# Window attention of a four-layer audio tower: query and value copies on ScalarE, the projection bias as a 65th row, a bank of its own for the input transposes, another order on TensorE

**Profile.** How to read it: one execution, slowest core, us unless ns; L and a number is a source line. 1 busy time by engine, 2 the same in 40 slices (tenths; PEclk the granted TensorE clock), 3 DMA queues, 4 the chain that set the end, 5 groups by cost and what they waited for, 6 DMA issues and landing times. The chain is left out here.

```text
span 1044.1 us, 19103 instructions
## 1 busy us (share of the span) xinstructions
PE 786.7 (75%) x5708; PEld 645.0 (62%) x5734; DVE 807.4 (77%) x2629; ACT 563.9 (54%) x1224; POOL 112.7 (11%) x96
## 2 busy tenths in 40 slices
PE   8888536677766777665569889997688777598887
PEld 5766536676766666654337777776356556376665
DVE  5877678998898988963468888886488887677774
ACT  2555477998888898872023343333144333265553
POOL 2111000000000000000011111110145433000000
PEclk8999868888898889978579999999689988688988
DMA  4323000000000000000000000000000000000001
GB/s 138 114 66 119 6 6 4 9 6 5 5 8 6 6 5 5 6 3 0 1 1 1 1 0 0 0 0 1 1 1 0 0 1 1 1 1 0 0 0 42
DMA packets 54330, 14.89 MB, mean 14 GB/s; under 512 B 51088, under 2 KB 53264, under 8 KB 53392
## 3 DMA queue, kind: packets, MB, share of 16 engines
q1 hardware_dynamic: 54288, 14.37, 5.6%
HBM read 6.89 MB, written 1.05 MB: 8 GB/s over the span
## 5 line engine op out<-in xcount | busy, mean ns | idle before, releaser
L717 PE MATMUL psum<-QK,Qd 128*128 (+12 forms) x512 | 101.9, 358 | 54.3 <-DVE top L878 52.1
L717 PEld LDWEIGHTS psum<-QK,Qd 128*128 128x128 f32 x512 | 96.2, 236 | 65.7 <-DVE top L878 40.1
L745 PE MATMUL psum<-PT,Vm 128*128 128x128 f32 (+1 forms) x512 | 99.2, 347 | 8.9 <-issue 7.1
L1214 POOL TENSOR_TENSOR Wn<-Wn,winv 128x1024 f32<-128x1024 f32 x16 | 32.0, 2001 | 571.9 <-DVE winv L1252 571.9
L790 ACT ACTIVATE Ex<-S,top 128x256 f32<-128x256 f32 (+15 forms) x256 | 81.9, 396 | 19.9 <-DVE top L878 19.8
L878 DVE CUSTOM_DVE_ANT_0 S<-psum,causal 128x256 f32<-128x256 f32 (+15 forms) x256 | 61.5, 296 | 39.6 <-PE psum L717 34.0
L745 PEld LDWEIGHTS psum<-PT,Vm 128*128 128x128 f32 x512 | 79.3, 203 | 15.3 <-issue 9.8
L800 ACT ACTIVATE Ex<-Ex,scale 128x256 f32<-128x256 f32 (+15 forms) x256 | 78.1, 398 | 11.5 <-DVE Ex L897 11.5
L887 DVE TENSOR_TENSOR_SCAN Ex<-tables_sb,Ex 128x2176 f32<-128x2176 f32 x16 | 75.0, 4684 | 5.1 <-ACT Ex L790 5.1
L220 PE MATMUL psum<-fill_x,fill_w 128*128 128x512 bf16 x190 | 67.3, 423 | 9.8 <-PEq L179 7.4
L729 PE MATMUL psum<-W,S 128*128 128x128 f32 x384 | 58.8, 315 | 5.3 <-ACT PT L833 2.9
(11 more groups left out here) (299 smaller groups left out, 1898.8 us busy)
## 6 DMA issues: line engine op xcount, KB each, us to landing
tables_sb<-tables SPq DMA_DIRECT2D x1, 2176.0 KB, 8.5
chunks<-x_chunks SPq DMA_DIRECT2D x16, 128.5 KB, 2.1
Qd<-S SPq DMA_DIRECT2D x2, 1024.0 KB, 5.0
Vm<-S SPq DMA_DIRECT2D x2, 1024.0 KB, 4.6
Qd<-QK SPq DMA_DIRECT2D x128, 8.0 KB
W<-weights SPq DMA_DIRECT2D x1, 1842.0 KB, 12.5
Vm<-V SPq DMA_DIRECT2D x32, 32.0 KB, 2.3
out<-h_all SPq DMA_DIRECT2D x1, 1024.0 KB, 3.9
```

Of the source, the lines that this page charges most:

```text
L717: last = t_.matmul(psum[:, (u * NB + n) % 2, at:at + SPAN[j]], Qd[:, u, j].rearrange("p h q -> p (h q)"), QK[:, bass.ds(b * ROWS, SPAN[j]) ...
L745: last = t_.matmul(psum[:, 6 + u, kb * P:ROWS], vm[kb], mine, start=(h == 0 and kb == 0), stop=(h == H - 1 and kb == 0), skip_group_check= ...
```

**Starting point.**

| what | value |
|---|---|
| median of 3 runs (lowest to highest) | 1046.68 us (1044.85 to 1049.52) |
| profiled execution: its time / its span | 1046.23 us / 1044.1 us |
| TensorE matmul, busy | 786.7 us (75%) |
| VectorE, busy | 807.4 us (77%) |
| ScalarE, busy | 563.9 us (54%) |
| GpSimd, busy | 112.7 us (11%) |
| first to last score matmul of the window layer | 748.5 to 874.9 us |
| mean granted TensorE clock, whole span | 0.873 |

**Reference program.**

```python
xw = x.reshape(B, nw, WS, C)                       # B=16, nw=4, WS=64, C=64; x is the layer-normed h
qkv = jnp.einsum('bnwc,oc->bnwo', xw, w_qkv).reshape(B, nw, WS, 3, H, HD)
q, k, v = (jnp.transpose(qkv[..., i, :, :], (0, 1, 3, 2, 4)) for i in range(3))
attn = jnp.einsum('bnhqd,bnhkd->bnhqk', q, k) * SCALE + rel_bias[rel_idx]
attn = jax.nn.softmax(attn, axis=-1)
out = jnp.einsum('bnhqk,bnhkd->bnhqd', attn, v)
out = jnp.transpose(out, (0, 1, 3, 2, 4)).reshape(B, nw, WS, C)
h = h + (jnp.einsum('bnwc,oc->bnwo', out, w_proj) + b_proj)
```

**Patch.**

- The scaled query copies (two) and the value copies (four) of a sequence go from VectorE to ScalarE, behind the input copy of b+2 and ahead of the exponential of b.
- The projection's weights go into a tile `proj_w` with the bias as row 64; `OnT` has a row of ones there, and VectorE's bias add falls away.
- The transposes of the input get bank 0. The values move into the bank of the output rows, so their matmuls wait for the copy of the transposed heads of b-2.
- TensorE's order in a step becomes scores, heads' transpose, projections, attention transposes, input transposes, rows out, heads. ScalarE starts a step with the copy of the transposed heads and copies the attention ahead of the input. VectorE scales the heads last.

```diff
-            V_BANK, QK_BANK, SCORE_BANK, AT_BANK, HEAD_BANK, ROW_BANK = 0, 1, 2, 4, 6, 7
-            X_BANK, X_AT = HEAD_BANK, TT * D
+            proj_w = sb(ctx, "proj_w", [P, D])
+            X_BANK, QK_BANK, SCORE_BANK, AT_BANK, HEAD_BANK, ROW_BANK = 0, 1, 2, 4, 6, 7
+            V_AT = ROWS + TT * D
...
+                    def qkv(b, u, outputs_there):
...
                         t_.matmul(psum[:, QK_BANK, 0:ROWS], w("a_qk", P), xT[:, u], start=True, stop=True)
+                        if outputs_there:
+                            after(pe, "oT_sb", b, 3)
                         for t in range(TT):
-                            last = t_.matmul(psum[:, V_BANK, t * D:(t + 1) * D],
+                            last = t_.matmul(psum[:, ROW_BANK, V_AT + t * D:V_AT + (t + 1) * D],
...
-                    def transpose_heads(b, u):
+                    def transpose_heads(b, u, values_there):
                         after(pe, "heads_sb", b)
+                        if values_there:
+                            after(pe, "v_sb", b + 2)
...
-                                             w("a_proj", P), start=True, stop=True)
+                                             proj_w[:], start=True, stop=True)
...
                     def step(b, u, there):       # TensorE
                         if there(0):
                             scores(b, u)
-                        if there(1):
-                            qkv(b + 1, 1 - u)
                         if there(-2):
-                            transpose_heads(b - 2, u)
+                            transpose_heads(b - 2, u, there(0))
+                        if there(1):
+                            qkv(b + 1, 1 - u, there(-2))
+                        if there(-1):
+                            transpose_attention(b - 1, 1 - u)
                         if there(2):
-                            transpose_x(b + 2, u, there(-2))
-                        if there(-1):
-                            transpose_attention(b - 1, 1 - u)
+                            transpose_x(b + 2, u)
                         if there(-2):
                             rows_out(b - 2, u)
                         if there(-1):
-                            heads(b - 1, 1 - u, there(2))
+                            heads(b - 1, 1 - u)
...
+                    def keep_q(b, u):            # ScalarE, was VectorE
+                        after(act, "scores", b, 2)
+                        for odd in range(2):
+                            last = a.activation(Qw[odd * D:(odd + 1) * D, u, :, odd, :], psum[0:D, QK_BANK, 0:ROWS]
+                                                .rearrange("p (t n k) -> p t n k", t=TT, n=2)[:, :, odd, :],
+                                                ACT.Copy, scale=DK ** -0.5)
+                        last.then_inc(at["q_sb"].sem, 1)
+                    def keep_v(b, u, outputs_there):
+                        after(act, "heads", b, 2)
+                        if outputs_there:
+                            after(act, "h_added", b, 3)
...
+                                last = a.activation(Vd[half * WS:(half + 1) * WS, u, odd::2, :, mine], vals[:, :, :, mine], ACT.Copy)
...
                     def added(b, u):
-                        st = Steps(dve, row_steps, 1, b)
-                        st.link(v.tensor_tensor(seq_rows(h_all, b), seq_rows(h_all, b),
-                                                bcast(w("a_proj_b")[:, None, :], [P, TT, D]), ALU.add))
                         after(dve, "rows", b)
```

More of the change, by code:

```diff
@@ L1343, in build @@
             at = stage_signals(names)
-            sum_steps, row_steps, ready = sem("win_sum_steps"), sem("win_row_steps"), sem("win_prepared")
+            sum_steps, ready = sem("win_sum_steps"), sem("win_prepared")
             def after(engine, name, b, before=0):
@@ L1357, in _, with transpose_x @@
                     t_ = nc.tensor
-                    def transpose_x(b, u, heads_before):
+                    def transpose_x(b, u):
                         after(pe, "xn", b)
                         after(pe, "xT_sb", b, 1)
-                        if heads_before:
-                            after(pe, "heads_sb", b, 4)
                         wait_apart(pe)
                         for t in range(TT):
-                            last = t_.transpose(psum[0:D, X_BANK, X_AT + t * P:X_AT + (t + 1) * P], xn[:, u, t, :], ident)
+                            last = t_.transpose(psum[0:D, X_BANK, t * P:(t + 1) * P], xn[:, u, t, :], ident)
                         last.then_inc(at["xT"].sem, 1)
-                    def qkv(b, u):
+                    def qkv(b, u, outputs_there):
                         after(pe, "xT_sb", b)
@@ L1398, in transpose_attention, with heads @@
                         last.then_inc(at["aT"].sem, 1)
-                    def heads(b, u, rows_ahead):
+                    def heads(b, u):
                         after(pe, "aT_sb", b)
@@ L1403, in heads @@
                         after(pe, "heads_sb", b, 1)
-                        if rows_ahead:
-                            after(pe, "xT_sb", b + 3)
                         for n in range(NW):
@@ L1431, in step @@
                             scores(b, u)
+                        if there(-2):
+                            transpose_heads(b - 2, u, there(0))
                         if there(1):
-                            qkv(b + 1, 1 - u)
-                        if there(-2):
-                            transpose_heads(b - 2, u)
-                        if there(2):
-                            transpose_x(b + 2, u, there(-2))
+                            qkv(b + 1, 1 - u, there(-2))
                         if there(-1):
                             transpose_attention(b - 1, 1 - u)
+                        if there(2):
+                            transpose_x(b + 2, u)
                         if there(-2):
@@ L1442, in step @@
                         if there(-1):
-                            heads(b - 1, 1 - u, there(2))
-                    fill(V_BANK, 16)
-                    pe.wait_ge(ready, 1)
+                            heads(b - 1, 1 - u)
+                    fill(X_BANK, 16)
+                    pe.wait_ge(ready, 3)
                     pipeline(pe, step, 3, 2)
@@ L1450, in _ @@
                     a = nc.scalar
+                    def keep_q(b, u):
[9 more added lines that the diff above has]
+                            after(act, "h_added", b, 3)
+                        for odd in range(2):
+                            vals = psum[odd * WS:(odd + 1) * WS, ROW_BANK, V_AT:V_AT + TT * D].rearrange(
+                                "p (t h s d) -> p t h (s d)", t=TT, h=HP, s=2)
+                            for half in range(2):
+                                mine = slice(half * DK, (half + 1) * DK)
+                                last = a.activation(Vd[half * WS:(half + 1) * WS, u, odd::2, :, mine], vals[:, :, :, mine], ACT.Copy)
+                        last.then_inc(at["v_sb"].sem, 1)
+                    act.wait_ge(ready, 3)
                     def step(b, u, there):
+                        if there(-2):
+                            after(act, "oT", b - 2)
+                            after(act, "rows", b - 2, 2)
+                            a.activation(OnT[0:D, u], psum[0:D, ROW_BANK, 0:ROWS], ACT.Copy).then_inc(at["oT_sb"].sem, 1)
                         if there(1):
@@ L1459, in step @@
                             last.then_inc(at["k_sb"].sem, 1)
[L1460 to L1467, removed]
                         if there(-1):
@@ L1472, in step @@
                                          psum[:, AT_BANK:AT_BANK + 2, :], ACT.Copy).then_inc(at["aT_sb"].sem, 1)
+                        if there(2):
+                            after(act, "xT", b + 2)
+                            after(act, "qkv", b + 2, 2)
+                            a.activation(xT[0:D, u], psum[0:D, X_BANK, 0:ROWS], ACT.Copy).then_inc(at["xT_sb"].sem, 1)
+                        if there(1):
+                            keep_q(b + 1, 1 - u)
+                            keep_v(b + 1, 1 - u, there(-2))
                         if there(0):
@@ L1500, in _ @@
                     v.memset(Qw[:], 0.0)
+                    v.memset(proj_w[:], 0.0)
                     v.memset(Vd[:], 0.0).then_inc(ready, 1)
                     dve.wait_ge(ready, 1)
+                    v.memset(OnT[D:D + 1], 1.0).then_inc(ready, 1)
+                    v.tensor_copy(proj_w[0:D], w("a_proj"))
+                    v.tensor_copy(proj_w[D:D + 1], w("a_proj_b")[D:D + 1]).then_inc(ready, 1)
                     def normalised(b, u):
@@ L1506, in normalised @@
                         normed(dve, 1, xn[:, u], b, at["xn"].sem)
[L1508 to L1525, removed]
                     def biased(b, u):
@@ L1569, in step @@
                             sums(b - 1, 1 - u)
-                        if there(1):
-                            keep_q(b + 1, 1 - u)
-                        if there(-1):
```

(5 more changed lines are left out.)

**Forecast.** VectorE was taken to bound the window layer; afterwards TensorE's work and a 7.0 us loop hold steps at about 7.1 us. Saving 1.2 us over 15 steps gives 18 us, less 3 us for clock: 15 us, so 1031 us (1023 to 1042).

**Outcome.** New time over old: 0.9962, so close to no change.

Over 12 runs of each, the kernel took 1044.08 us (1041.33 to 1047.67) where the kernel before took 1049.22 us: a ratio of 0.9962 with a 95% interval from 0.9945 to 0.9979. It is faster by about 4 us by that ratio and by 5.1 us by the two medians, at most about 0.5%, where 15 us were forecast. The profiled execution has a span of 1045.9 us.

The account below looks back on a forecast made before the run.

Parts of the forecast that it names:

- VectorE set the pace of the window layer: Window layer: VectorE is busy 13.92 of 16.00 us, TensorE 12.99, so work taken off VectorE is on the path.
- the query copies, value copies and bias add are worth 1.72 us a step: VectorE's step: two copies of 273 ns, four of 219 ns and a 297 ns add leave, together 1.72 us.
- It had room: ScalarE in a window-layer step: its work rises from 3.8 to about 5.2 us and still has room.
- falls to 5.5 us; with the 1.1 us of gaps that stay it needs 6.6 us: VectorE's step: busy time drops from 7.2 to 5.5 us; with 1.1 us of gaps it needs 6.6 us.
- a loop closes: Window-layer step: exponential, heads' copy, value matmuls, key copy and GpSimd's two operations (1.91, 1.90 us) form a 7.0 us loop.
- about 3.2 us had been estimated: Loop's part outside GpSimd's operations: copies, value matmuls and exponential take about 3.2 us, the author's estimate.
- 7.1 us forecast: Window-layer step after the change: about 7.1 us instead of about 8.3 us, saving 1.2 us a step.
- 6.7 us: TensorE in a window-layer step: it has 6.7 us of work, so not all the removed time comes back.
- 3 us go back where scores run at the half clock: Window layer: half-clock scores take 3.62 instead of 1.96 us; two or three more such steps exposed cost 3 us.
- The rival named: Half clock on TensorE through most of the layer: step some 9.5 us, kernel about 1064 us; chance of slower 0.06.
- Its 1 us for the other matmuls: TensorE at half clock: a step's matmuls other than the scores cost about 1 us more, beside 1.66 us for scores.

Follow-up runs that it names:

- the collision put into the kernel before: Kernel before, with VectorE's normalisation of b+3 moved right behind the row tops, where GpSimd starts its subtraction; 1082.76 us, 1.0343 of before.
- the fill: Changed kernel, with GpSimd filling a spare tile in place of subtracting the row tops; 1025.98 us, 0.9782 of before.

**Why the prediction was wrong.**

The main cause: the change put VectorE's normalisation beside GpSimd's work, its multiply beside the subtraction of the row tops, and there VectorE was held until GpSimd's operation ended, 0.15 us before the multiply did. The multiply of the normalised tile took a median of 1.77 us in place of 0.29 us, and the subtraction of the mean ahead of it a mean of 0.62 us in place of 0.29 us: 1.48 + 0.33 = 1.8 us a step came back, where 1.72 us had been taken off VectorE. The kernel ran in 1044.08 us against 1049.22 us. With the normalisation alone moved to the head of VectorE's step, everything else of the change kept, it ran in 1026.87 us against 1047.60 us; with the normalisation left in place and GpSimd writing a spare tile for as long, 1.91 us, the multiply was back at 0.29 us and the kernel at 1025.98 us.

- That VectorE set the pace of the window layer, so that work taken off it is on the path: borne out as far as tested. Once it was not held, the gain was 20.7 us. How much of that is the work taken off VectorE, how much the new order on TensorE and how much the clock (the layer's 16 scores took 34.9 us together in place of 42.7 us) was not separated.
- That the query copies, value copies and bias add are worth 1.72 us a step: right in size, and ScalarE took the copies at the same 0.27 and 0.22 us each. It had room, as said.
- That VectorE's remaining work "falls to 5.5 us; with the 1.1 us of gaps that stay it needs 6.6 us": the step that failed. It took the durations of the operations that stay from the old order, though the change moves them in time. In the old order the normalisation ran while GpSimd paused (292 ns in every steady step). In the new order nothing stands between the sums and it, so its first operation starts while the key spreading ends or just before the subtraction starts, and its multiply with the subtraction under way. VectorE stayed busy for 14.35 of 16.00 us.
- That a loop closes from the exponential through the copy of the transposed heads, the value matmuls, the key copy and GpSimd's two operations to the next exponential, worth 7.0 us: right, and close in size, but the held multiply hid it. With the normalisation moved, this loop set the step: GpSimd paused for 3.04 us where about 3.2 us had been estimated, and the step was 6.80 us against 7.1 us forecast, with TensorE busy for about 6.2 us of it (43.71 of 48.00 us) and not 6.7 us. In the changed kernel another ring was longer: the end of the subtraction came back through the held multiply, then the residual add, the moments and the head scaling to TensorE. GpSimd's pause grew to 4.46 us, and from end to end of two subtractions it measured 8.27 us in a full-clock step.
- That 3 us go back where scores run at the half clock: not so. In the kernel before, the slow scores that this was taken from ran at a granted clock of 0.53 (3.62 us from 820.35 us), the quick ones at 1.00 (1.96 us from 811.98 us). With the normalisation first, scores took 1.98 us in all but the first two of 16 steps, with a granted clock of 1.00 from 784 to 832 us. In the changed kernel, too, only one steady step met the half clock (3.78 us of scores at 0.50 from 826.58 us, 0.68 over 816 to 832 us).
- The rival named, TensorE at the half clock through most of the layer, did not come. Its 1 us for the other matmuls of a step was the author's estimate; with the collision put into the kernel before, the stretch from the projections to the attention transposes took 2.31 us at a clock of 0.54 (from 803.30 us) and 1.26 us at 1.00 (from 812.02 us), 1.05 us more. What came was no rival of the list: VectorE's multiply held by GpSimd's subtraction, 1.77 us in place of 0.29 us.

The proof from the other side: in the kernel before, moving the normalisation alone to just behind the row tops, where it meets the subtraction in one step and the key spreading in the next, made the multiply 1.78 us and the kernel 1082.76 us against 1047.60 us. Part of those 35 us is TensorE at the half clock in every other step, and about 7 us lie in the last layer, unexplained.

**What to carry to other kernels.**

When an edit reorders an engine, don't take the durations of the operations that stay from the old trace without looking at what GpSimd does at their new place: here a VectorE multiply with both inputs in SBUF, and a small copy within SBUF, ended only behind a GpSimd operation that reads SBUF (1.77 us in place of 0.29 us, and a mean of 0.82 us in place of 0.17 us), and the profile counted that as busy time, not idle (the multiply's group had 1.0 us of idle time before it, against 0.9 us). The sign to look for is a group of unchanged shape whose mean grew, with its end just behind the end of a GpSimd row (0.15 us for the multiply, 0.02 us for the copy). The cure here was order alone: such operations went into GpSimd's pause, and what runs beside GpSimd now is mostly a reduction, an add with an input in PSUM and the moments.

**What the runs showed of the hardware that had not been expected.**

- Two other operations of VectorE with one input in SBUF were not held here: the residual add, with one input in PSUM, took 0.28 us beside GpSimd's key spreading (at 790.95 us with the normalisation first) as beside the fill, and the reduction for the sums took 1.21 us beside the key spreading (at 789.53 us) as in the kernel before (a mean of 1209 ns from 760 to 840 us).
- A copy of 128 x 4 within SBUF was held too. With the normalisation first, the copy of the moments fell beside the subtraction and took a mean of 822 ns from 760 to 840 us, against 170 ns in the kernel before. In the timeline it ends at 786.39 us, the subtraction at 786.37 us. In one step of the kernel before, at 849.11 us, it met the key spreading (849.01 to 850.92 us) and took 1.83 us, to 850.94 us. With the normalisation first the hold is a further 0.65 us a step on VectorE, though no wait on TensorE in that step ended with it: its two gaps, 0.16 and 0.50 us, ended with copies on ScalarE.
- GpSimd hardly paid. In the changed kernel its subtraction took 1.95 us where it met VectorE's operation already running, against 1.90 us in the kernel before. With the normalisation put behind the row tops, its key spreading took 2.05 us in place of 1.91 us where it began together with VectorE's subtraction of the mean.
- TensorE had its full clock here with the longer step too. In the kernel before, scores took 2.59 us or more in eight of 16 steps, each time behind 0.92 to 3.08 us of idle time (one step ran at 1.96 us behind 1.57 us). With the normalisation first only the first two were so slow, and in the changed kernel, with its steps of 8.27 us, only three (the granted clock was 1.00 from 784 to 816 us). There, in the steady steps, TensorE's idle time stood behind the scores and not before them; whether that is why wasn't tested.
